# Steps of layer 3, the first image's seams and a row of constants, reordered in a fused vision and text block

## Chip, cores and metric

The kernel runs on one core of a Trainium2 chip. The metric is the device time of one execution in microseconds (us); less is better. The kernel before takes 343.38 us as the median of three runs (342.78 to 343.48).

## What is computed

The reference, cut to what matters. `B` is 8, an image has 256 rows of 256, and 77 rows of text are appended to its edge map, so a batch item has S = 333 tokens of 256 features.

```python
def tok(x, scharr):                       # (8, 3, 256, 256) -> (8, 256, 256)
    gray = einsum('bchw,c->bhw', x, GRAY)
    edges = conv(gray, scharr, SAME)      # two 3 x 3 filters
    return abs(edges).sum(channels) / 2

def attn(x, ...):                         # per item, along the tokens
    h = layernorm(x) * ln_g + ln_b
    mixed = depthwise_conv3(h) + mix_b
    u, x_state = tanh(mixed @ Wi + bi), tanh(mixed @ Wsin + bsin)
    decay, select = sigmoid(mixed @ Wd + bd), sigmoid(mixed @ Wsel + bsel)
    states = scan(decay * state + (1 - decay) * x_state)
    y, g = select * states @ Wso + bso, sigmoid(mixed @ Wg + bg)
    return x + (g * y + (1 - g) * u) @ Wout + bout

def ffn(x, k0, k1, k2, s0, s1, s2):       # k: booleans, read as +1 / -1
    h = 2 * relu(s0 * (concat(x, -x) @ w(k0)))    # 256 -> 1024
    h = 2 * relu(s1 * (h @ w(k1)))                # 1024 -> 1024
    return s2 * (h @ w(k2))                       # 1024 -> 256

h = concat(tok(x), txt)
h = h + attn(layernorm(h))
return h + ffn(layernorm(h))
```

## The kernel before

Each engine runs its own program in the order in which it is written, with semaphores between them. TensorE (PE) does all matrix products; ScalarE (ACT) the activations and the "high" halves; VectorE (DVE) the convolution taps, statistics, scan and "low" halves; GpSimd (POOL) only the reciprocal roots; SyncE (SP) issues most transfers.

The items are software pipelined. `step(b)` runs the three feed-forward layers of item b, the mixer of item b + 1, and tokens (edges, first normalization) of item b + 2. Steps 0 to 6 have a mixer (`mixer=True`); step 0 is written out with `first=True`, steps 1 to 4 are a loop of two, 5, 6 and 7 are written out. Step 7 has layers alone.

The feed-forward products are in float16. An activation is kept as a high half (`r1h`, made by ACT in `hidden_high`) and a low half (`r1l`, made by DVE in `hidden_low`), each 128 features x 333 tokens x 8 blocks; pair q of the four pairs of blocks is ready when DVE has counted `r1l_ok` up. Layer 3 takes blocks 0 to 5 (`early`) and 6 and 7 (`late`, pair 3, which is the last thing that layer 2 gives). For the two tiles of 128 image tokens the halves are the stationary operand (`layer3`, 8 x 2 products a tile, 256 columns each). For the 77 text tokens the weights are stationary and both halves stream (`layer3_text`, 2 x 8 products of 154 columns): the result stands transposed and in two halves, which ACT copies (`text_low_half`) and DVE adds (`sum_text`), and which PE transposes back (`text_to_tokens`). Then DVE writes the outputs (`finish`: tiles 0 and 1, then the text tile, `fin` 1 and 2), which frees the two banks of `LAYER3` = `Q[1]`; pair 1 of the next step's layer 1 waits for them, its first half for `fin` 1 and its second for `fin` 2. Between lie `transposes(norm2, ...)`, which turn the next item's second normalization for the next step's layer 1; from them ACT makes `x2h` (`x2_high`) and DVE `x2l` (`x2_low`).

The preamble does item 0's convolution on PE, as row products with band matrices (`conv_rows(n, c, j, dx)`, channel c, block j of 128 rows) and a product for the row beyond the block's edge (`conv_seam(n, c, j)`), whose operand two transfers bring (`seam_rows[0]`). ACT takes the absolute values (`edge_fold_block(j, c)`), counted in `first_abs`; DVE adds the channels (`tokens_first`) and goes on to the first normalization. `keep_busy(count)` multiplies a zero tile. A row of 277 constants (18 taps, 3 scales, 256 of `bout`) is loaded to one partition and spread over 128 by products with a column of ones: once the taps, once all.

## Time and profile before

| | us |
|---|---|
| median of three runs | 343.38 (342.78 to 343.48) |
| the profiled execution's own time | 343.24 |
| its span, first to last instruction | 341.4 |
| outside the span | 1.84 |
| PE busy | 335.2 |
| DVE busy | 270.0 |
| ACT busy | 154.5 |

The granted clock of TensorE is 1.000 over the whole span. Busy time of PE counts products that overlap; where the next one starts is the better measure, and the rows below give starts.

### The profile page before, as it was taken

The page shows a single profiled execution, that of the slowest core. Times are in us where ns is not written, and L with a number is a line of the kernel's source. Part 1 is how long each engine was busy: PE and PEld are TensorE (multiplying, and loading weights), DVE is VectorE, ACT ScalarE, POOL GpSimd, SP SyncE. Part 2 cuts the span into 40 slices and gives each one's busy share as a digit, 9 for nine tenths or more (in the row PEclk, how much of TensorE's full clock was granted, in tenths as well). Part 3 has the DMA queues.
Part 4 walks back from the last instruction along what each step waited for, and adds up shares of the span by engine and source line. Part 5 has one row for each costly group of instructions (what it writes and reads, how often), then busy time and mean ns, then how long its engine had stood idle before and what let it go on. Part 6 is the DMA issues. An engine that isn't in the chain of part 4 may idle for free.

```text
span 341.4 us, 6007 instructions
## 1 busy us (share of the span) xinstructions
PE 335.2 (98%) x2228; PEld 239.0 (70%) x2228; DVE 270.0 (79%) x588; ACT 154.5 (45%) x270; POOL 28.5 (8%) x45
## 2 busy tenths in 40 slices
PE   8989999999999999999999999999999999999996
PEld 6856766686666866777666866777666875777665
DVE  5699799989998899979998899979998875625122
ACT  5577665358513663057522664047622545034110
POOL 5110300021001100101001100001001100000000
PEclk9999999999999999999999999999999999999999
DMA  6940050001500123001500023001200010001001
GB/s 195 320 114 9 1 154 11 2 1 42 163 2 0 41 63 102 2 0 41 155 8 0 17 86 102 0 0 43 71 2 0 2 40 2 0 3 40 2 0 40
DMA packets 15516, 16.00 MB, mean 47 GB/s; under 512 B 2358, under 2 KB 13715, under 8 KB 15495
## 3 DMA queue, kind: packets, MB, share of 16 engines
q1 hardware_dynamic: 14948, 15.37, 14.4%
q10 hardware_dynamic: 547, 0.35, 0.4%
q8 instruction: 13, 0.21, 0.3%
q14 instruction: 8, 0.07, 0.1%
HBM read 9.82 MB, written 2.73 MB: 37 GB/s over the span
## 4 chain that ended last, share of the span: by engine, by line
PE 92%; DVE 5%; POOL 1%; issue 1%; ACT 0%; DVEq 0%; POOLq 0%
PE psQ L1200 24%; PE psQ L1201 24%; PE psQ L1253 6%; PE psA L1124 5%; PE psB L1193 5%; PE psB L1124 5%; PE psQ L1209 3%; PE psA L1088 2%; PE psB L1131 2%; PE psQ L1264 2%; PE psQ L1113 2%; PE psA L1183 2%; PE psB L1135 1%; PE psB L1200 1%; PE psB L1201 1%; PE psQ L1281 1%
## 5 line engine op out<-in xcount | busy, mean ns | idle before, releaser
L1200 PE MATMUL psQ<-r0h,w 128*128 128x333 f16 x512 | 145.7, 304 | 0.0
L1201 PE MATMUL psQ<-r0l,w 128*128 128x333 f16 x512 | 145.7, 304 | 0.0
L513 ACT ACTIVATE r<-psQ 128x666 f16<-128x666 f32 x32 | 23.2, 724 | 106.3 <-PE psQ L1201 106.2
L1200 PEld LDWEIGHTS psQ<-r0h,w 128*128 128x128 f16 x512 | 49.4, 97 | 26.2 <-issue 3.2
L697 DVE SCALAR_TENSOR_TENSOR edge<-gray,taps,edge 128x512 f32<-128x512 f32 x96 | 67.1, 745 | 0.2
L1201 PEld LDWEIGHTS psQ<-r0l,w 128*128 128x128 f16 x512 | 49.5, 97 | 23.2
L857 DVE SCALAR_TENSOR_TENSOR r<-psQ,r 128x666 f16<-128x666 f32 x32 | 27.3, 853 | 31.4 <-ACT r L513 31.4
L1253 PE MATMUL psQ<-w,r 128*128 128x256 f16 x224 | 26.7, 273 | 0.0
L421 POOL TENSOR_TENSOR rs<-var,neg_half 128x3 f32<-128x3 f32 x8 | 9.5, 1187 | 205.8 <-DVE var L833 205.8
L1253 PEld LDWEIGHTS psQ<-w,r 128*128 128x128 f16 x224 | 21.6, 98 | 2.9
L857 DVE SCALAR_TENSOR_TENSOR r0l<-psQ,r0h 128x666 f16<-128x666 f32 x24 | 20.3, 850 | 3.5 <-ACT r0h L513 3.5
L513 ACT ACTIVATE r0h<-psQ 128x666 f16<-128x666 f32 x24 | 17.4, 727 | 8.8 <-PE psQ L1201 6.5
L417 POOL TENSOR_TENSOR rs<-var,neg_half 128x3 f32<-128x3 f32 x16 | 14.5, 919 | 63.4 <-DVE var L746 63.4
L1124 PE MATMUL psB<-mixT,w_in 128*128 128x333 f32 x64 | 19.5, 444 | 0.0
L1193 PE MATMUL psB<-w_out,zT 128*128 128x256 f32 (+1 forms) x84 | 19.3, 379 | 0.0
L1124 PE MATMUL psA<-mixT,w_in 128*128 128x333 f32 x60 | 18.9, 455 | 0.0
L1200 PE MATMUL psQ<-x2h,w 128*128 128x333 f16 x64 | 18.5, 305 | 0.0
L1201 PE MATMUL psQ<-x2l,w 128*128 128x333 f16 x64 | 18.5, 304 | 0.0
L1193 PEld LDWEIGHTS psB<-w_out,zT 128*128 128x128 f32 (+1 forms) x84 | 14.7, 176 | 3.0
L1124 PEld LDWEIGHTS psB<-mixT,w_in 128*128 128x128 f32 x64 | 12.0, 189 | 6.1 <-issue 0.5
L1124 PEld LDWEIGHTS psA<-mixT,w_in 128*128 128x128 f32 x60 | 10.8, 190 | 5.8 <-issue 1.6
L509 ACT ACTIVATE x2h<-psA,sgn 128x333 f16<-128x333 f32 x16 | 7.8, 537 | 14.2 <-PE psA L1088 14.2
(149 smaller groups left out, 485.9 us busy)
## 6 DMA issues: line engine op xcount, KB each, us to landing
img<-in_x_dram SPq DMA_DIRECT2D x7, 768.0 KB, 5.0
gray<-gray SPq DMA_DIRECT2D x12, 225.8 KB
out_dram<-outb SPq DMA_DIRECT2D x7, 256.0 KB
k_raw<-in_L_ffn_k_dram SPq DMA_DIRECT2D x1, 1024.0 KB, 6.2
w_in<-in_w_pack_dram SPq DMA_DIRECT2D x1, 704.0 KB, 7.6
h<-in_txt_dram SPq DMA_DIRECT2D x8, 77.0 KB
out_dram<-outb SPq DMA_DIRECT2D x7, 77.0 KB
img<-in_x_dram SPq DMA_DIRECT2D x4, 128.0 KB, 3.2
```

Of the source, the lines that this page charges most:

```text
L417: nc.gpsimd.tensor_tensor(rs1[:, form], var1[:, form], neg_half[:], ALU.pow).then_inc(pow1.sem, 1)
L421: nc.gpsimd.tensor_tensor(rs2[:], var2[:], neg_half[:], ALU.pow).then_inc(pow2.sem, 1)
L509: act_fn(x2h[:, f, 0:S], A[:, f, 0:S], ACT.Copy, scale=sgn[:, 0:1]).then_inc(x2h_ok.sem, 1)
L513: act_fn(dst[:, 2 * q:2 * q + 2, 0:S], src[:, :, 0:S], ACT.Relu).then_inc(done.sem, 1)
L697: V.scalar_tensor_tensor(edge[c][:], gray[:, par, dy, :, dx:dx + D], taps[:, tap:tap + 1], edge[c][:], ALU.mult, ALU.add).then_inc(edge_ac ...
L857: V.scalar_tensor_tensor(dst[:, 2 * q:2 * q + 2, 0:S], src[:, :, 0:S], 0.0, high[:, 2 * q:2 * q + 2, 0:S], ALU.max, ALU.subtract).then_inc ...
L1124: last = mm(dst, w[:, k, f * P:(f + 1) * P], mixT[:, k], start=(k == 0), stop=(k == NF - 1))
L1193: last = mm(Bk[0:rows, t // 2, (t % 2) * D:(t % 2 + 1) * D], lhs, w_out[:, k], start=(k == 0 and t != 1), stop=(k == NF - 1), skip_group_c ...
L1200: mm(dst, lhs, high[:, k, 0:S], start=first, stop=False)
L1201: return mm(dst, lhs, low[:, k, 0:S], start=False, stop=last)
L1209: last = mm(LAYER1[0][:, m, 0:S], w0[:, k, m * P:(m + 1) * P], part[:, k, 0:S], start=(part is x2h and k == 0), stop=(part is x2l and k == ...
L1253: last = mm(dst, half[:, k, t * P:(t + 1) * P], w2[:, k], start=(k == 0 and part == 0 and t != 1), stop=(k == NH - 1 and part == 1), skip_ ...
```

## The change

Four edits.

1. In steps with a mixer, layer 3 on PE goes in another order: tile 0's early blocks, the text's early blocks, the text's late blocks, the transposes, tile 1's early blocks, both tiles' late blocks. In step 0 the transposes come behind tile 1's early blocks. Before, it was both tiles' early blocks, the transposes, all of the text, the late blocks.
2. ACT copies the text's low half ahead of `x2_high`; DVE adds the text's halves behind the statistics and ahead of the variance and `x2_low`. Before, both came behind the `x2` halves.
3. In item 0's convolution the seams of block 0 come ahead of channel 1's rows of block 1; item 1's first rows go block by block, each behind its own wait.
4. The whole row of constants comes to 128 partitions by one broadcast transfer on SP, ahead of the load of image 1; PE's product with 277 columns and ACT's copy of it go, and PE has `keep_busy(6)` where it had `keep_busy(3)`.

The number of products of layer 3 and of the convolution is unchanged.

```diff
+            sp.dma_start(rows_all[:], row_pack.partition_broadcast(P)).then_inc(ld_rows, 16)
             load_image(1, 1)
...
 # ACT, step and first_step
                 if mixer:
+                    text_low_half(b)
                     x2_high(n)
-                    text_low_half(b)
...
-            act.wait_ge(rows_psum, 2)
-            act_fn(rows_all[:], Bk[:, 1, 0:row_width], ACT.Copy).then_inc(rows_set, 1)
...
 # DVE, step
                 if tokens:
+                    norm1_stats(t)
+                if mixer:
+                    sum_text(b)
+                if tokens:
                     tokens_variance(t)
                 if mixer:
                     x2_low(n)
-                    sum_text(b)
...
-            dve.wait_ge(rows_set, 1)
+            dve.wait_ge(ld_rows, 16)
...
 # PE, step
-                    layer3(b, early)
-                    transposes(norm2, norm2_ok, n, pe_t2)
+                    layer3(b, (0,), early)
+                    layer3_text(b, early)
                     wait(pe, r1l_ok, b, NPAIR)
-                    layer3_text(b)
-                    layer3(b, late)
+                    layer3_text(b, late)
+                    if not first:
+                        transposes(norm2, norm2_ok, n, pe_t2)
+                    layer3(b, (1,), early)
+                    if first:
+                        transposes(norm2, norm2_ok, n, pe_t2)
+                    layer3(b, range(2), late)
                     text_to_tokens(b)
...
-            mm(Bk[:, 1, 0:row_width], ones[:], rows_one[:], start=True, stop=True).then_inc(rows_psum, 1)
-            keep_busy(3)
+            keep_busy(6)
...
+            pe.wait_ge(seam_w_set, 2)
+            pe.wait_ge(seam_rows[0], 32)
+            for c in range(2):
+                conv_seam(0, c, 0)
             for dx in range(3):
                 conv_rows(0, 1, 1, dx)
-            pe.wait_ge(seam_w_set, 2)
-            pe.wait_ge(seam_rows[0], 32)
+            for c in range(2):
+                conv_seam(0, c, 1)
+            wait(pe, gray_sum, 1, 2)
             for j in range(2):
-                for c in range(2):
-                    conv_seam(0, c, j)
-            wait(pe, gray_sum, 1, 2)
-            pe.wait_ge(first_abs, 3)
-            for dx in range(3):
-                for j in range(2):
+                pe.wait_ge(first_abs, 2 * j + 1)
+                for dx in range(3):
                     conv_rows(1, 0, j, dx)
```

PE's instructions in the preamble (L1113 of before and L1115 of the change are `conv_rows`, L1116 and L1118 `conv_seam`). Before:

```order
L1113 MATMUL psQ<-gray,band 128x256 [waits band_set] x3
L1113 MATMUL psQ<-gray,band 128x256 x3
L1116 MATMUL psQ<-seam,seam_w 128x256 [waits seam_rows0,seam_w_set]
L1116 MATMUL psQ<-seam,seam_w 128x256 x3
L1113 MATMUL psQ<-gray,band 128x256 [waits first_abs,gray_sum]
```

The change:

```order
L1115 MATMUL psQ<-gray,band 128x256 [waits band_set] x3
L1118 MATMUL psQ<-seam,seam_w 128x256 [waits seam_rows0,seam_w_set]
L1118 MATMUL psQ<-seam,seam_w 128x256
L1115 MATMUL psQ<-gray,band 128x256 x3
L1118 MATMUL psQ<-seam,seam_w 128x256 x2
L1115 MATMUL psQ<-gray,band 128x256 [waits first_abs,gray_sum]
```

Two of the four seam products have moved ahead of three row products, and with them the wait for the seam transfers. Each of these products is two instructions in the trace.

PE's instructions in layer 3 of the loop's first step (L1253 and L1255 are `layer3`, L1264 and L1266 `layer3_text`, L1088 and L1090 the transposes, L1272 and L1275 `text_to_tokens`, L1209 and L1211 the next step's layer 1). Before:

```order
L1253 MATMUL psQ<-w,r 128x256 [waits r1l_ok,w_ready2]
L1253 MATMUL psQ<-w,r 128x256 x23
L1088 MATMUL psA<-identw,norm 128x128 [waits norm2_ok]
...
L1264 MATMUL psQ<-r,w 128x154 [waits r1l_ok]
L1264 MATMUL psQ<-r,w 128x154 x15
L1253 MATMUL psQ<-w,r 128x256 x8
L1272 MATMUL psQ<-identw,textT 77x128 [waits text_sum]
```

The change:

```order
L1255 MATMUL psQ<-w,r 128x256 [waits r1l_ok,w_ready2]
L1255 MATMUL psQ<-w,r 128x256 x11
L1266 MATMUL psQ<-r,w 128x154 x12
L1266 MATMUL psQ<-r,w 128x154 [waits r1l_ok]
L1266 MATMUL psQ<-r,w 128x154 x3
L1090 MATMUL psA<-identw,norm 128x128 [waits norm2_ok]
...
L1255 MATMUL psQ<-w,r 128x256 x20
L1275 MATMUL psQ<-identw,textT 77x128 [waits text_sum]
```

The wait for the last pair of low halves (`r1l_ok`) stood behind 24 products and 6 transposes and stands behind 12 and 12 products now; behind the last text product there were 8 products ahead of L1272, and there are 6 transposes and 20 products ahead of L1275.

DVE's instructions at the same place (L869 and L868 are `sum_text`, L851 and L850 `x2_low`, L874 and L873 the first of `finish`). Before:

```order
L740 BN_STATS st<-h 128x6
...
L745 TENSOR_SCALAR var<-mom 128x3 [waits ln1]
L746 TENSOR_SCALAR var<-mom 128x3
L851 SCALAR_TENSOR_TENSOR x2l<-psA,sgn,x2h 128x333 [waits x2h_ok] x2
L869 TENSOR_TENSOR textT<-psQ,textL 128x154 [waits text_lo]
L750 SCALAR_TENSOR_TENSOR nmr<-mom,rs 128x3 [waits pow1]
...
L874 SCALAR_TENSOR_TENSOR outb<-psQ,s_all,h 128x512 [waits pe_f3]
```

The change:

```order
L739 BN_STATS st<-h 128x6
L868 TENSOR_TENSOR textT<-psQ,textL 128x154 [waits text_lo]
...
L744 TENSOR_SCALAR var<-mom 128x3 [waits ln1]
L745 TENSOR_SCALAR var<-mom 128x3
L850 SCALAR_TENSOR_TENSOR x2l<-psA,sgn,x2h 128x333 [waits x2h_ok] x2
L749 SCALAR_TENSOR_TENSOR nmr<-mom,rs 128x3 [waits pow1]
...
L873 SCALAR_TENSOR_TENSOR outb<-psQ,s_all,h 128x512 [waits pe_f3]
```

The sum of the text's halves has moved from behind `x2_low` to right behind the last statistics.

## Rows read from the trace of the kernel before

**Rows 1.** The page, part 1: busy us, share of span, instructions.

```profile
PE 335.2 (98%) x2228; PEld 239.0 (70%) x2228; DVE 270.0 (79%) x588; ACT 154.5 (45%) x270; POOL 28.5 (8%) x45
```

**Rows 2.** The waits: who waited for whom; us in total, times, longest.

```profile
PEld psQ L1272 <- DVE textT L869: 1.7, 7, 0.6
```

**Rows 3.** Timeline of the preamble: start, duration, engine, instructions [idle before <- releaser].

```profile
8.20 3.43 PEld L1113 LDWEIGHTS psQ<-gray,band 128*128 128x128 f32 x16
11.65 1.70 PEld L1116 LDWEIGHTS psQ<-seam,seam_w 128*128 128x128 f32 x8
...
6.78 0.82 SPq L334 DMA_DIRECT2D seam<-gray  x1
...
12.50 1.68 ACT L463 ACTIVATE edge_abs<-psQ 128x256 f32<-128x256 f32 x4 [3.56 <-PE psQ L1116]
...
14.57 0.39 DVE L714 TENSOR_TENSOR h<-edge_abs 128x256 f32<-128x256 f32 x1
14.69 2.37 ACT L583 ACTIVATE w<-k_raw,w_aff 128x1024 f16<-128x1024 uint8 x2 [0.52 <-DMA k_raw<-in_L_ffn_k_dram]
...
17.36 0.60 ACT L591 ACTIVATE norm<-h,nmr,rs 128x256 f32<-128x256 f32 x1 [0.30 <-DVE nmr L750]
...
18.27 1.22 DVE L846 TENSOR_TENSOR w<-k_raw 128x1024 f16<-128x1024 uint8 x1
```

**Rows 4.** Stretches: PE, PEld, DVE, ACT, POOL busy, granted clock, DMA share, GB/s.

```profile
6.00:7.00 1.00, 1.00 (x4) 0.83 (x3) 0.93 (x4) 1.00 (x4) 0.31 (x1) 1.00 1.09 386
8.00:9.00 1.00, 1.00 (x6) 0.89 (x5) 0.93 (x4) 0.63 (x1) 0.00 (x0) 1.00 0.02 6
```

**Rows 5.** Timeline of layer 3 in step 1.

```profile
110.84 2.64 PEld L1253 LDWEIGHTS psQ<-w,r 128*128 128x128 f16 x24
...
112.21 0.85 DVE L857 SCALAR_TENSOR_TENSOR r<-psQ,r 128x666 f16<-128x666 f32 x1
...
113.60 0.74 PE L1088 MATMUL psA<-identw,norm 128*128 128x128 f32 x6
...
114.18 1.25 PE L1264 MATMUL psQ<-r,w 128*128 128x154 f16 x16
...
115.26 1.03 PE L1253 MATMUL psQ<-w,r 128*128 128x256 f16 x8
...
115.84 0.31 DVE L869 TENSOR_TENSOR textT<-psQ,textL 128x154 f32<-128x154 f32 x1
...
116.20 0.21 PEld L1272 LDWEIGHTS psQ<-identw,textT 128*77 128x77 f32 x2 [0.18 <-DVE textT L869]
...
116.48 0.73 PE L1209 MATMUL psQ<-x2h,w 128*128 128x333 f16 x4
...
117.00 0.47 DVE L878 SCALAR_TENSOR_TENSOR outb<-psQ,s_all,h 77x256 f32<-77x256 f32 x1
```

**Rows 6.** Timeline of layer 3 in step 0.

```profile
71.81 2.78 PE L1253 MATMUL psQ<-w,r 128*128 128x256 f16 x24
...
72.77 0.85 DVE L857 SCALAR_TENSOR_TENSOR r<-psQ,r 128x666 f16<-128x666 f32 x1 [0.54 <-ACT r L513]
...
74.43 0.74 PE L1088 MATMUL psA<-identw,norm 128*128 128x128 f32 x6
...
75.14 0.97 ACT L509 ACTIVATE x2h<-psA,sgn 128x333 f16<-128x333 f32 x2 [0.41 <-PE psA L1088]
...
76.14 1.03 DVE L851 SCALAR_TENSOR_TENSOR x2l<-psA,sgn,x2h 128x333 f16<-128x333 f32 x2
...
77.73 0.73 PE L1209 MATMUL psQ<-x2h,w 128*128 128x333 f16 x4
...
78.05 0.47 DVE L878 SCALAR_TENSOR_TENSOR outb<-psQ,s_all,h 77x256 f32<-77x256 f32 x1
```

**Rows 7.** Timeline of layer 3 in step 6.

```profile
304.94 2.78 PE L1253 MATMUL psQ<-w,r 128*128 128x256 f16 x24
...
305.90 0.85 DVE L857 SCALAR_TENSOR_TENSOR r<-psQ,r 128x666 f16<-128x666 f32 x1 [3.68 <-ACT r L513]
```

More of the change, by code:

```diff
@@ L96, in early_fusion_kernel @@
         w_at, w_width = spans(W_PARTS)
-        rows_one = sb("rows_one", [1, row_width])
+        rows_one = sb("rows_one", [1, 18])
         ones = sb("ones", [1, P])
@@ L203, in early_fusion_kernel @@
         rows_psum = sem("rows_psum")
-        rows_set = sem("rows_set")
+        ld_rows = sem("ld_rows")
         ld_taps3 = sem("ld_taps3")
@@ L355, in step @@
                 store(b)
-            sp.dma_start(rows_one[:], row_pack.unsqueeze(0)).then_inc(ld_row, 16)
+            sp.dma_start(rows_one[:], row_pack[0:18].unsqueeze(0)).then_inc(ld_row, 16)
             for j in range(2):
@@ L543, in first_step @@
                 normalize2(1, 1)
+                text_low_half(0)
                 x2_high(1)
-                text_low_half(0)
                 normalize(2, 0)
@@ L890, in tokens_variance @@
             def tokens_variance(n):
-                norm1_stats(n)
                 moments(n, ln1, st1, mom1)
@@ L929, in first_step @@
                 tokens_done(2)
+                norm1_stats(2)
+                sum_text(0)
                 tokens_variance(2)
                 x2_low(1)
-                sum_text(0)
                 norm1_bias(2, 0)
@@ L1245, in layer2, with layer3 @@
                 last.then_inc(pe_f2.sem, 1)
-            def layer3(n, ks):
-                for t in range(2):
+            def layer3(n, tiles, ks):
+                for t in tiles:
                     dst = LAYER3[:, 0, t * D:(t + 1) * D]
@@ L1257, in layer3, with layer3_text @@
                     last.then_inc(pe_f3.sem, 1)
-            def layer3_text(n):
+            def layer3_text(n, ks):
                 for f in range(NF):
                     dst = LAYER3[:, 1, f * D:f * D + 2 * TXT]
-                    for k in range(NH):
+                    for k in ks:
                         last = mm(dst, w2[:, k, f * P:(f + 1) * P], r1[:, :, k, 2 * P:S],
                                   start=(k == 0 and f == 0), stop=(k == NH - 1), skip_group_check=True)
-                last.then_inc(pe_text.sem, 1)
+                if ks[-1] == NH - 1:
+                    last.then_inc(pe_text.sem, 1)
             def text_to_tokens(n):
@@ L1332, in _ @@
             pe.wait_ge(ld_row, 16)
-            mm(Bk[:, 0, 0:18], ones[:], rows_one[:, 0:18], start=True, stop=True).then_inc(rows_psum, 1)
-            mm(Bk[:, 1, 0:row_width], ones[:], rows_one[:], start=True, stop=True).then_inc(rows_psum, 1)
-            keep_busy(3)
+            mm(Bk[:, 0, 0:18], ones[:], rows_one[:], start=True, stop=True).then_inc(rows_psum, 1)
+            keep_busy(6)
             pe.wait_ge(first_gray, 1)
@@ L1349, in _ @@
                 conv_rows(0, 1, 0, dx)
+            pe.wait_ge(seam_w_set, 2)
+            pe.wait_ge(seam_rows[0], 32)
+            for c in range(2):
+                conv_seam(0, c, 0)
             for dx in range(3):
                 conv_rows(0, 1, 1, dx)
-            pe.wait_ge(seam_w_set, 2)
-            pe.wait_ge(seam_rows[0], 32)
+            for c in range(2):
+                conv_seam(0, c, 1)
+            wait(pe, gray_sum, 1, 2)
             for j in range(2):
-                for c in range(2):
-                    conv_seam(0, c, j)
-            wait(pe, gray_sum, 1, 2)
-            pe.wait_ge(first_abs, 3)
-            for dx in range(3):
-                for j in range(2):
+                pe.wait_ge(first_abs, 2 * j + 1)
+                for dx in range(3):
                     conv_rows(1, 0, j, dx)
-            pe.wait_ge(first_abs, 3)
             for dx in range(2):
```

## Prediction

> **What bounds the kernel now.** I read the page's busy times first: PE is busy 335.2 us of a span of 341.4 [rows 1]. So nearly all time is products issued one behind another, and a reordering that removes none of them can only win what PE loses in gaps. The chain of work that ended last says the same: it runs on PE, except in the preamble, where it passes through ACT, DVE and POOL, and once a step around layer 3. The waits then name the gap in the steps: seven times PE's next weight load, the text's transpose back (L1272), waits for DVE's sum of the text's halves, 1.7 us in total, 0.6 us of it once [rows 2]. Two places are left to price: the preamble [rows 3, 4] and the end of the steps 0 to 6 [rows 5 to 7].
>
> **What layer 3 costs PE before.** In step 0 the 24 early products run from 71.81 to the transposes at 74.43, 0.109 us each [rows 6]. In step 1 the six transposes take 113.60 to 114.18 (0.58), the 16 text products 114.18 to 115.26 (0.0675 each) [rows 5]; 8 late products are 0.87 at 0.109, two transposes 0.19 at a sixth of 0.58 each. Without a gap that is 2.62 + 0.58 + 1.08 + 0.87 + 0.19 = 5.34 us from the first layer 3 product to the next step's first (L1209). Step 1 began at 113.60 - 2.62 = 110.98 and reached L1209 at 116.48: 5.50, so 0.16 is lost [rows 5]. Step 0 took 77.73 - 71.81 = 5.92, so 0.58 is lost [rows 6]. The other five mixer steps look like step 1. All that the new order can win is 0.58 + 6 x 0.16 = 1.54 us, a little under the 1.7 of waits since a load is asked for ahead of its product.
>
> **Steps 1 to 5.** The text now waits for the last low halves behind 12 products of 0.109 and 12 of 0.0675: it wants to go on at 110.98 + 1.31 + 0.81 = 113.10, its weight load a little earlier. DVE's last low half (L857) ends at 112.21 + 0.85 = 113.06, and a semaphore takes some 0.05 more (L869 ends 116.15, L1272 starts 116.20) [rows 5], so 113.11. Before, this wait had a microsecond of slack, hidden by the 12 products of tile 1 and the transposes; that cover is moved behind it. The load goes some 0.08 late. In L1272 a load about 0.15 late cost 0.16, so I take 0.10 for the new wait. What comes then: four text products, transposes, 20 products. The text's sum is wanted some 2.2 us behind the last text product and is long done, so the 0.16 goes. Net 0.16 - 0.10 = 0.06 a step, 0.30 over five. The bounds are 0.16 (the new wait hides in the load's lead) and 0 (it costs as much as the old one).
>
> There is one more limit. DVE's outputs free the banks that pair 1 of layer 1 overwrites. Before, the second output (L878) ended at 117.47, 2.21 behind the late products' start at 115.26, and pair 1's second half wanted its load at 116.48 + 8 x 0.1425 + 0.28 - 0.14 = 117.76. Now the late products start 0.10 later, at 115.36, L878 ends at 117.57 with the semaphore at 117.62, and the load is wanted at 117.70. It fits by under 0.1, so nothing larger than my 0.06 to 0.16 could be kept. Moving DVE's sum (0.31) ahead of the variance delays the normalization's scale by as much; ACT and `x2_low` have it to spare, since PE wants `x2l` only 0.57 behind L1209.
>
> **Step 0.** No new wait: the low half ends at 72.77 + 0.85 = 73.62, 1.81 behind the start, and is wanted at 2.12 [rows 6]. But here the transposes stand behind tile 1's early products, at 71.81 + 1.31 + 0.81 + 0.27 + 1.31 = 75.51 instead of 74.43. ACT's `x2h` starts 0.71 behind the transposes (74.43 to 75.14), so at 76.22, and DVE's `x2l` half of that pair's 0.97 and a handover later, at about 76.79 instead of 76.14 [rows 6]. From there to the end of the second output DVE needed 76.14 to 78.52, 2.38 us, now less the text's sum that has moved ahead, at most its 0.31: 78.86 or later, with the semaphore 78.91. PE, with no gap, would be at L1209 at 77.15 and want that bank's load at 77.15 + 1.28 = 78.43. It waits 0.48 or more. So of 0.58 at most 0.10 is left: the stall changes its place, from the text's sum to `fin`. I take 0, since DVE's instructions overlap by a little and the one taken out shortens the row by less than its length; the upper bound is 0.58, if DVE should be done earlier.
>
> **Step 6.** The low half ends at 306.75, 1.81 behind 304.94 [rows 7], so no new wait, and DVE has no third item to serve. It keeps its 0.16. Step 7 has no such order and is unchanged.
>
> **Preamble, the seams.** PE's loads go one every (11.65 - 8.20) / 16 = 0.216 us [rows 3]. Three row products, six instructions, now stand behind block 0's seams, which begin at 11.65 - 1.29 = 10.36. ACT began the absolute values 0.85 behind the first seam (12.50), 0.42 each [rows 3]. Block 0's two now end at 11.21 + 0.84 = 12.05 instead of 13.34. Block 1's seams stay where they were, and its two end at 14.18 as before. DVE's sum for block 1 (L714) started at 14.57, since DVE was still at block 0, 1.23 behind 13.34 [rows 3]. Now block 0 is through at 12.05 + 1.23 = 13.28, and DVE starts block 1 at 14.22: 0.35 earlier. The chain behind it to step 0's first product has no fixed point I can find: DVE's and POOL's work moves with it; ACT's text normalization (17.36) moves up to the end of the weight conversions, 14.69 + 2.37 = 17.06, 0.30 earlier, and image tokens were the later ones; DVE's `w0` conversion (18.27), next on the chain, moves by 0.35 [rows 3]. I take 0.35.
>
> **Preamble, the constants.** PE loses a 277-column product and gets three more zero products; both lie ahead of the first gray block, for which PE waits anyway, so 0. ACT's copy and its 0.4 us go, hidden as well. The broadcast is 128 x 277 x 4 bytes, 142 KB; at the 386 GB/s that the engines reached at 6 to 7 us it is 0.37 us, and one more issue of about 0.4 us on SP ahead of image 1, the text and nothing else that is not behind a wait: the seam transfer at 6.78 waits for DVE's gray sum [rows 3]. The DMA engines' share is 0.02 at 8 to 9 us [rows 4]: all earlier loads are through, the next weights only start then. The 0.37 falls into that hole and `k1`, for which ACT waits until 14.69, is not later. So 0.
>
> The Trainium skill, in "DMA: Bandwidth & Descriptors" under "Queues, rings and completion order", says that each DMA engine takes the descriptors of one ring in order; by that alone everything behind the broadcast on SP's queue lands later, `k1` too. The trace agrees with the order but shows the queue run empty in between, so the rule's result is a rival and not the sum.
>
> **The sum.** 0.35 + 0 + 5 x 0.06 + 0.16 = 0.81 us off the profiled execution's 343.24 (span 341.4 and 1.84 around it): 342.43. The median of the runs lies 0.14 above that execution, so the median should be 342.6. A difference of 0.2% is 0.7 us, about what a measurement of this kernel can tell from no change; the forecast is only just beyond it.
>
> **Rivals.**
> - The broadcast pushes `k1` by its 0.37: conversions end at 17.43, the text's normalization at 18.03 instead of 17.96, and the preamble keeps at most 0.14. For it: the engines are full but for that hole. Against: the hole [rows 4]. Total 0.6, median 342.8, no change that can be told.
> - The boundary gives back everything: the new wait costs 0.16 in steps 1 to 5, and step 6's gain goes to `fin`. For it: both fit by less than 0.1. Total 0.35, median 343.0, no change.
> - The waits cost nothing: 6 x 0.16 + 0.35 = 1.3, median 342.1; with step 0's 0.58 too, 341.5. For it: a load is asked for ahead. Against: step 0's arithmetic.
> - Slower, by one mechanism: the seam transfers. PE now wants both at 10.36 instead of 11.65, issued at about 6.78 and taking 0.82 to issue [rows 3]. Each microsecond past 10.36 holds PE's rows and block 1's seams. Block 1's sum then starts at 14.22 plus the delay, so so from 0.35 on the preamble loses, from 0.81 on the whole sum is gone, and a landing at 11.65, the latest that before allows, with 0.37 more for the broadcast, gives 1.66 of delay: 1.66 - 0.81 = 0.85 us slower than before, 344.2. Against it: the 6 GB/s in 8 to 9 us [rows 4] are 6 KB, just these two transfers of 3 KB, so the data had moved by 9.
>
> **Chances.** The likeliest case 0.45 (its own range 342.3 to 342.9, two thirds of it beyond 0.2%), the broadcast 0.17, all given back 0.12, nothing lost 0.15, the seams late or something like it 0.11. Faster by over 0.2%: 0.30 + 0.15 and a little of the broadcast's case, 0.47. Slower 0.11, the rest 0.42. The range for 8 in 10 goes from the full recovery, 341.5, to a seam delay of half its bound, 343.6.
>
> **What the changed profile would show.** Right: the block 1 sum on DVE near 14.2, step 0's first product 0.35 earlier; no wait of the text's transpose for its sum; a new wait of PE's text product for DVE's low half of under 0.1, five times; one of about 0.5 in step 0 for the output; layer 3 to L1209 in about 5.44 us in steps 1 to 5. Wrong: seam loads behind 10.4, `k1`'s conversion behind 14.7, or a step boundary of 5.34 or of over 5.5. What would make the forecast wrong is above all the new wait's price, since it counts five times, and any fixed point in the preamble's chain that I have missed.

## The result and the profile after

The changed kernel takes 342.62 us (median of 15 runs, 341.39 to 343.10) where the kernel before took 343.22 beside it (15 runs, 342.68 to 344.18): a difference of 0.60 us or 0.17% between the medians. The ratio estimated from all the runs is 0.9974, 95% interval [0.9965, 0.9983], so the gain is small but clear of 1. The profiled execution took 342.41 us (span 340.6) against 343.24 (span 341.4), 0.83 less, where the sum of the forecast had 0.81. The total came out as forecast, but by luck and not by the forecast's terms, as the rows show.

The page of the changed kernel, part 1, answers to [rows 1]. PE is busy 1.7 us less.

```profile
PE 333.5 (98%) x2232; PEld 238.9 (70%) x2232; DVE 269.6 (79%) x588; ACT 154.0 (45%) x269; POOL 28.7 (8%) x45
```

The waits of PE's weight loads no longer have the row of [rows 2]. In its place stand two waits for the outputs that free the banks of the next step's layer 1 (columns: what waited, for what, us in total, times, the longest):

```profile
PEld psQ L1202 <- DVE outb L873: 0.5, 1, 0.5
PEld psQ L1202 <- DVE outb L877: 0.3, 1, 0.3
```

Layer 3 of step 1 in the timeline of the changed kernel (start, duration, engine, instructions, count; in brackets the idle time before and what ended it), which answers to [rows 5]. Twelve products of tile 0 start at 111.05, the next step's first product follows at 116.46: 5.41 us, where it was 5.50. The sum `textT` is ready at 114.34 and PE wants it near 116.2.

```profile
111.05 1.47 PE L1255 MATMUL psQ<-w,r 128*128 128x256 f16 x12
...
112.28 0.85 DVE L856 SCALAR_TENSOR_TENSOR r<-psQ,r 128x666 f16<-128x666 f32 x1
112.36 1.28 PE L1266 MATMUL psQ<-r,w 128*128 128x154 f16 x16
...
113.48 0.73 PE L1090 MATMUL psA<-identw,norm 128*128 128x128 f32 x6
...
114.04 0.30 DVE L868 TENSOR_TENSOR textT<-psQ,textL 128x154 f32<-128x154 f32 x1
114.05 2.35 PE L1255 MATMUL psQ<-w,r 128*128 128x256 f16 x20
...
116.24 0.38 PE L1275 MATMUL psQ<-identw,textT 128*77 128x128 f32 x2
...
116.46 0.73 PE L1211 MATMUL psQ<-x2h,w 128*128 128x333 f16 x4
```

Step 0 of the changed kernel, the answer to [rows 6]. L1211 comes 5.38 behind 72.01 instead of 5.92, but `x2_low` starts at 77.00, and the outputs behind it hold PE for 0.48 and 0.28 (the first output, L873, and the second, L877).

```profile
72.01 1.47 PE L1255 MATMUL psQ<-w,r 128*128 128x256 f16 x12
...
75.72 0.74 PE L1090 MATMUL psA<-identw,norm 128*128 128x128 f32 x6
...
77.00 1.04 DVE L850 SCALAR_TENSOR_TENSOR x2l<-psA,sgn,x2h 128x333 f16<-128x333 f32 x2 [0.52 <-ACT x2h L510]
...
77.39 0.73 PE L1211 MATMUL psQ<-x2h,w 128*128 128x333 f16 x4
...
78.03 0.74 DVE L873 SCALAR_TENSOR_TENSOR outb<-psQ,s_all,h 128x512 f32<-128x512 f32 x1
...
78.82 0.10 PEld L1202 LDWEIGHTS psQ<-x2h,w 128*128 128x128 f16 x1 [0.48 <-DVE outb L873]
...
79.21 0.10 PEld L1202 LDWEIGHTS psQ<-x2h,w 128*128 128x128 f16 x1 [0.28 <-DVE outb L877]
```

The preamble of the changed kernel answers to [rows 3]. Block 1's sum (L713) starts at 14.60, 0.03 later than before, not 0.35 earlier: gray waited for a load of the image until 7.35 (6.27 in the kernel before), and ACT's `k1` conversion (L584) starts at 15.60 instead of 14.69.

```profile
7.35 0.43 DVE L680 SCALAR_TENSOR_TENSOR gray<-img,gray_b 128x256 f32<-128x256 f32 x1 [1.16 <-DMA img<-in_x_dram]
...
7.83 3.30 PE L1115 MATMUL psQ<-gray,band 128*128 128x256 f32 x14 [1.30 <-DVE gray L680]
...
10.75 0.84 PEld L1118 LDWEIGHTS psQ<-seam,seam_w 128*128 128x128 f32 x4
...
14.60 0.42 DVE L713 TENSOR_TENSOR h<-edge_abs 128x256 f32<-128x256 f32 x1
...
15.60 2.37 ACT L584 ACTIVATE w<-k_raw,w_aff 128x1024 f16<-128x1024 uint8 x2 [1.03 <-DMA k_raw<-in_L_ffn_k_dram]
...
17.87 0.59 ACT L592 ACTIVATE norm<-h,nmr,rs 128x256 f32<-128x256 f32 x1
...
18.51 0.20 PEld L1090 LDWEIGHTS psA<-identw,norm 78*128 78x128 f32 x2 [0.15 <-ACT norm L592]
```

The last two rows are what the late `k1` does: ACT comes to the text's normalization at 17.87 (17.36 before), and PE's transposes of the text wait for it. From block 1's sum to ACT's first `mixT` it is 4.30 us (14.60 to 18.90), where the kernel before takes 4.13 (14.57 to 18.70).

Counted by the first layer 3 product of each step, against [rows 5 to 7] and their like, PE is 0.20 late at step 0 (72.01 against 71.81) and 0.76 early at step 7 (332.37 against 333.13). So the seven mixer steps gave 0.96: 0.13 (step 0), 0.09, 0.33 (step 2), 0.10, 0.08, 0.10 and 0.13 (step 6). The preamble took 0.20: 0.03 up to block 1's sum, 0.17 behind it, by `k1`. In every run whose layer 3 was not touched, the distance from layer 3's first product to the next step's first comes back within 0.01 us. What varies from one execution to the next is the preamble: step 0's layer 3 starts anywhere from 71.72 to 72.82 in all of them but one, which is told below (zero products early). So one profile is enough to read a step, while the preamble needs medians.

### The profile page after: what moved, and what is told of

Same layout as the page of the kernel before. It is cut to its first block, busy times and chain, and to the rows that moved or that the text cites. A ratio compares the mean times of both kernels' runs of the same rounds, so it can differ in the third digit from the quotient of the medians.

```text
span 340.6 us, 6015 instructions
## 1 busy us (share of the span) xinstructions
PE 333.5 (98%) x2232; PEld 238.9 (70%) x2232; DVE 269.6 (79%) x588; ACT 154.0 (45%) x269; POOL 28.7 (8%) x45
## 4 chain that ended last, share of the span: by engine, by line
PE 89%; DVE 5%; DMA 2%; issue 1%; POOL 1%; SPq 1%; ACT 1%; DVEq 0%; POOLq 0%
PE psQ L1202 24%; PE psQ L1203 24%; PE psQ L1255 7%; PE psA L1126 5%; PE psB L1195 5%; PE psB L1126 5%; PE psA L1090 3%; PE psQ L1211 2%; PE psB L1133 2%; PE psQ L1266 2%; DMA img<-in_x_dram 2%; PE psA L1185 2%; PE psB L1137 1%; PE psB L1203 1%; PE psB L1202 1%; PE psQ L1284 1%
## 5 line engine op out<-in xcount | busy, mean ns | idle before, releaser
L1255 PE MATMUL psQ<-w,r 128*128 128x256 f16 x224 | 26.9, 272 | 0.0
L1255 PEld LDWEIGHTS psQ<-w,r 128*128 128x128 f16 x224 | 21.6, 98 | 2.9
L454 ACT ACTIVATE edge_abs<-edge 128x512 f32<-128x512 f32 x12 | 7.5, 629 | 13.1 <-DVE edge L696 12.9
```

Of the source, the lines that this page charges most:

```text
L454: act_fn(edge_abs[c][:], edge[c][:], ACT.Abs).then_inc(edge_abs_ok.sem, 1)
L1255: last = mm(dst, half[:, k, t * P:(t + 1) * P], w2[:, k], start=(k == 0 and part == 0 and t != 1), stop=(k == NH - 1 and part == 1), skip_ ...
```

## The experiments

"The distance" below is the one from layer 3's first product to the next step's first (L1209 or L1211).

**Layer 3 alone.** The kernel before with the new order in layer 3 on PE, ACT and DVE, nothing of the preamble.

```
+                    layer3(b, (0,), early)
+                    layer3_text(b, early)
+                    wait(pe, r1l_ok, b, NPAIR)
+                    layer3_text(b, late)
+                    if not first:
+                        transposes(norm2, norm2_ok, n, pe_t2)
...
```

> Only the first two edits: layer 3's order on TensorE and the text's copy and sum ahead on ACT and DVE. If the step boundaries give what the trace of the change shows, seven mixer steps take 0.96 us less in all (0.13, 0.09, 0.33, 0.10, 0.08, 0.10, 0.13), with the first layer 3 product of step 0 at 71.81 as before: ratio 0.9972. If the 0.33 of step 2 was a chance of one execution and not the loop's return hidden behind the new order, it is 0.09 there and 0.7 in all, ratio 0.998.

Measured: 342.37 us against 343.47, ratio 0.9967 [0.9954, 0.9980]. The distances are those of the changed kernel, so all of the gain that the traces and medians can show is here.

**The rows back.** The changed kernel with the 277 constants spread by a product again: layer 3 and the seams are left.

```
+            mm(Bk[:, 1, 0:row_width], ones[:], rows_one[:], start=True, stop=True)
+            act_fn(rows_all[:], Bk[:, 1, 0:row_width], ACT.Copy)
-            keep_busy(6)
+            keep_busy(3)
-            sp.dma_start(rows_all[:], row_pack.partition_broadcast(P))
```

> The change with its fourth edit undone: the row of constants is spread by TensorE's 277-column product and ACT's copy again, and there is no broadcast transfer. Theory A, the broadcast holds up image 0's last block although it is issued behind it: DVE's last gray product starts near 6.27 us as before instead of 7.35, nothing waits over 1 us for image 0's second block, the seams' 0.35 us come out, step 0's first layer 3 product starts near 71.46 (71.81 before, 72.01 in the change), and the time is 0.96 + 0.35 = 1.3 us below before, about 342.0. Theory B, the late block was a chance of that execution or comes from something else: the block is late here as often as in the change, and the time is that of the change, 0.6 below before.

Measured: 342.46 against 343.47, 0.9971 [0.9957, 0.9986], not to be told from layer 3 alone or from the whole change (0.9974). As far as medians can say, the broadcast costs nothing. The trace bears out neither theory whole: the second gray block is in time (6.32), as the first theory has it, but step 0's layer 3 starts at 72.14 and not at 71.46.

**The broadcast alone, and the seams alone,** each on the kernel before.

> Only the fourth edit: the broadcast transfer instead of the product and the copy. Theory A (the broadcast shares the engines with image 0's last block, though behind it in the queue): the block lands about 1.1 us later, everything behind the second gray block with it, up to 1.1 us slower (344.3), less what later waits absorb (the weights' load, issued behind the seam transfer, was waited for 0.5 us). Theory B (it is harmless): same time as before within 0.1 us.

> Only the third edit: block 0's seams ahead. By the forecast: DVE's sum for block 1 near 14.22 instead of 14.57 and everything behind it 0.35 us earlier, ratio 0.999. Rival: the seam transfers land later than 10.36 and TensorE waits for them, or the chain has another fixed point (the weights' load for which ACT waits until 14.69), and nothing comes out.

Measured: the broadcast 343.18, 0.9992 [0.9981, 1.0004]; the seams 343.30, 0.9993 [0.9983, 1.0003]. Neither can be told from nothing. With the seams alone block 1's sum was at 15.12, not near 14.22, in a kernel whose PE was slow until 9.3 us (below). In the profiled execution with the broadcast the gray of block 1's last load started at 6.36, so the broadcast does not always bring the late load of 7.35 above. It may do so at times: of the eight kernels with the broadcast, two have that gray late (7.35 and 7.56), and of the six without it none (6.27 to 6.59).

The execution with the broadcast alone shows two things. First, its preamble is the earliest of the first six (block 1's sum at 13.97), yet step 0's layer 3 starts at 71.72, only 0.09 ahead of the kernel before. From DVE's first `mixT` (18.89) to there it took 52.83 us; the kernel before and the changed kernel took 52.4 (from 19.41 and 19.61). The ACT rows say where 0.46 went (ACT, broadcast alone):

```profile
22.64 0.63 ACT L440 ACTIVATE gray_a<-img 128x512 f32<-128x512 f32 x1 [1.19 <-DMA img<-in_x_dram]
23.29 0.54 ACT L490 ACTIVATE dec<-psB,cols 64x333 f32<-64x333 f32 x1
```

ACT takes image 2's gray ahead of step 0's gates (`gray_first(2, 0)` in front of `gate_state(0)`), and image 2 lands at 22.6. An earlier preamble does not pass that point.

Second, PE's speed in the first ten microseconds. The granted clock stands at 1.00 in these rows, but the weight loads of the gray products are 0.43 us apart and then 0.216. The run with the zero products early, below, has the same loads at a granted clock of 0.50 from 17.5 to 21.7 us, 0.43 apart, and at 1.00 from 22.1 on, 0.216 apart. So the spacing of 0.43 is that of 1.2 GHz, though the row says 1.00. The windows count them, first for the broadcast alone, then for the rows back (stretch, length, PEld busy and loads, granted clock, DMA share, GB/s):

```profile
7.00:8.00 1.00, 0.89 (x6) 1.00 1.09 385
```

```profile
7.00:8.00 1.00, 0.82 (x4) 1.00 0.52 177
8.00:9.00 1.00, 0.82 (x3) 1.00 0.11 39
```

Read load by load, the spacing halves at 8.0, 8.5, 9.3, 9.3 and 9.9 us in the five kernels that spread the constants by a product ahead of the zero products. In the eight with the broadcast and six zero products it is at 5.8, 5.9, 6.0 and 7.3, and in the four others somewhere in or before an idle stretch of PE that ends at 6.8, 6.9, 7.0 and 8.0. One microsecond at the lower rate is 0.5 us of PE's work, where PE is what waits. The Trainium skill, in "TensorE: Matmul & The Clock Gate", Part 1, says that the point of the change differs from run to run of one kernel. The traces agree in part: with one execution for each kernel, both groups scatter by 1.5 us or more, but they meet only at 8.0.

**Six zero products early, no broadcast.** This was to tell whether the zero products or the transfer bring the earlier rise.

```
-            mm(Bk[:, 1, 0:row_width], ones[:], rows_one[:], start=True, stop=True)
-            keep_busy(3)
+            keep_busy(6)
...
+            mm(Bk[:, 1, 0:row_width], ones[:], rows_one[:], start=True, stop=True)
             for dx in range(3):
                 conv_rows(0, 1, 0, dx)
```

> The changed kernel without its broadcast transfer: the row of 277 constants is spread by a product again, but six zero products stand where the change has them (three stood behind the spreading product before), and the spreading product stands behind the first block's products for channel 0. Theory A (what TensorE computes in the first microseconds sets when its granted clock rises: full arrays of zeros in an unbroken row make it early, one-partition products do not count much): weight loads change from some 0.43 us to 0.22 us apart at about 6 us, as in the changed kernel (5.8) and in the broadcast alone (6.4). Theory B (the broadcast itself, or chance): the change comes at 8 to 9.3 us, as in the four kernels with the old row of products. By both, layer 3 of every step as in the changed kernel (5.38 to 5.41 us from its first product to the next step's first). Theory C (the broadcast made the last blue block late, 7.35 us in the changed kernel's profiled execution): that gray product starts at 6.3 to 6.6 us here.

Measured: 350.41 us, 7 us more than the kernel before (343.40 beside it). The spacing halved between 8.0 and 8.4. That speaks against theory A's 6 us and is what theory B had, but B holds both the broadcast and chance, and this is one execution, so the cause of the earlier rise stays open. The last load's gray came at 6.59, as theory C has it, but so it does in most kernels with the broadcast. What the edit cost is the better finding. ACT's queue (its instructions, the DMA queues from 15 to 15.5 us, PE, and the windows with PE, PEld, DVE, ACT, POOL, clock, DMA share, GB/s):

```profile
10.52 0.40 ACT L615 ACTIVATE rows_all<-psB 128x277 f32<-128x277 f32 x1 [3.26 <-PE psB L1355]
10.58 0.80 ACTq L618 DMA_DIRECT2D seam<-gray  x1
```

```profile
q1 hardware_dynamic: 70, 0.20, 101.9%
q10 hardware_dynamic: 6, 0.00, 2.1%
```

```profile
16.06 2.04 PE L1119 MATMUL psQ<-seam,seam_w 128*128 128x256 f32 x4 [4.08 <-DMA seam<-gray]
```

```profile
15.00:16.00 1.00, 0.00 (x0) 0.00 (x0) 0.00 (x0) 0.00 (x0) 0.00 (x0) 0.57 0.74 280
16.00:17.00 1.00, 0.94 (x2) 0.84 (x3) 0.00 (x0) 0.00 (x0) 0.00 (x0) 0.50 0.17 34
...
22.00:23.00 1.00, 1.00 (x6) 0.87 (x6) 0.31 (x1) 0.73 (x2) 0.00 (x0) 1.00 0.39 139
```

ACT's copy waited for the moved product and held the 3 KB seam transfer behind it: issued at 10.58 (6.72 in the kernel before), now behind SP's `k0`, `k1` and the 704 KB of `w_in`, issued from 7.96 on. ACT's own queue (q10) moves its six packets only between 15.0 and 15.5 (none are there from 10.5 to 15), when SP's load is nearly through, and PE stood idle for 4.08 us. Then its clock was granted at 0.50 until 22, that is 1.2 GHz, and what PE did in these six microseconds took double. This is the forecast's slower rival, the late seam, made real by another edit: its mechanism is right, and its price was too low. The rival counts the delay less 0.81: with PE's seam product at 16.06 instead of 10.36 that is 4.9 us slower. It left the clock out. The Trainium skill, in "DMA: Bandwidth & Descriptors" under "Issuing engines are not separate DMA queues", says that transfers issued by different engines run on the same 16 DMA engines and interleave with each other. The trace agrees with the first: both queues' packets use the same engines. It does not bear out the second here, since none of the small transfer's packets went between those of the large ones for over 4 us, and the measurement decides.

**PE's loop written out,** in the kernel before. Step 2 of the kernel before had lost 0.23 more than its neighbours (5.73 against 5.50).

```
-            with pe.Fori(1, B - 3, 2) as b0:
-                for k in range(2):
-                    step(b0 + k)
+            for b in range(1, B - 3):
+                step(b)
```

> The kernel before with TensorE's loop over steps 1 to 4 written out. Theory A (the 0.23 us by which step 2's layer 3 is longer than that of its neighbours, 5.73 against 5.50 us, is the loop's return, which hides only while TensorE has a queue of work and is laid bare by the wait for textT just ahead of it): 5.50 us in step 2 as in the others. Theory B (chance, or another engine): 5.73 stays. By both the other steps keep 5.50.

Measured: 5.50 in step 2 (150.73 to 156.23) and in its neighbours. First the weight loads in the kernel before, then in this one:

```profile
154.94 0.21 PEld L1272 LDWEIGHTS psQ<-identw,textT 128*77 128x77 f32 x2 [0.18 <-DVE textT L869]
155.44 0.40 PEld L1209 LDWEIGHTS psQ<-x2h,w 128*128 128x128 f16 x4 [0.29 <-issue]
```

```profile
155.95 0.21 PEld L1272 LDWEIGHTS psQ<-identw,textT 128*77 128x77 f32 x2 [0.18 <-DVE textT L869]
156.12 0.49 PEld L1209 LDWEIGHTS psQ<-x2h,w 128*128 128x128 f16 x4
```

So the 0.23 was the return of the loop. With the wait for `textT` gone, the return is free in the changed kernel (5.41 in step 2). The likely reason, argued and not shown by itself: the sequencer can jump back unseen only while PE has work queued, and the wait had emptied the queue two transposes before the loop's end. The whole run was not faster (343.96), because its preamble was a microsecond later (72.82 at step 0).

**PE's order alone.** The changed kernel with ACT's and DVE's order as before.

```
-                    text_low_half(b)
                     x2_high(n)
+                    text_low_half(b)
```

and in the same way `sum_text` behind `x2_low` on DVE.

> The changed kernel with ScalarE's and VectorE's rows as before (x2_high ahead of text_low_half, tokens_variance and x2_low ahead of sum_text): TensorE's order alone. Theory A (TensorE's order carries the gain of steps 1 to 6, where the second transposes end at 114.07 us of the changed trace, x2_low would be through at some 115.7 and the sum at 116.0, just ahead of the closing transposes at 116.13; in step 0, whose second transposes stand last, the sum falls behind x2_high and x2_low): distance from layer 3's first product to the next step's first 5.41 to 5.5 us in steps 1 to 6, and about 6.3 us in step 0 against 5.38, with a wait for textT of some 0.9 us there. Theory B (the sum has to stand early on DVE and ACT in every step): 5.5 us or more in steps 1 to 6 with a wait for textT in each.

Measured: 5.41, 5.53, 5.41, 5.41, 5.41 and 5.38 in steps 1 to 6 and 6.59 in step 0; in all 343.30, no gain left (one run). Step 2 has 0.12 of the loop's return back: there the sum is ready at 155.40, only 0.1 ahead of PE's load of it, which fits the reason given above. Step 0, from ACT's and DVE's side:

```profile
76.36 0.97 ACT L510 ACTIVATE x2h<-psA,sgn 128x333 f16<-128x333 f32 x2 [1.50 <-PE psA L1089]
...
77.88 0.31 DVE L868 TENSOR_TENSOR textT<-psQ,textL 128x154 f32<-128x154 f32 x1
...
78.24 0.21 PEld L1274 LDWEIGHTS psQ<-identw,textT 128*77 128x77 f32 x2 [1.27 <-DVE textT L868]
```

In steps 1 to 6 the order on PE carries most of the gain, 0.68 of 0.83 us, and step 0 loses 0.66. The order on ACT and DVE is needed where the second transposes stand late: there `x2_high` and `x2_low` would hold the sum up by the whole of them.

**The transposes ahead of the late text products,** in steps 1 to 6 of the changed kernel.

```
                     layer3_text(b, early)
+                    if not first:
+                        transposes(norm2, norm2_ok, n, pe_t2)
                     wait(pe, r1l_ok, b, NPAIR)
                     layer3_text(b, late)
-                    if not first:
-                        transposes(norm2, norm2_ok, n, pe_t2)
```

> The changed kernel with the six second transposes ahead of the text's late products in steps 1 to 6. Theory A (the 0.07 us by which a changed step is longer than its 5.34 us of products is the text's late products waiting for the last low half): the distance from layer 3's first product to the next step's first falls from 5.41 to 5.34 to 5.36 us in steps 1 to 5, and the text's 16 products show 1.25 us, or two pieces without a wait; 0.3 us in all if fin does not take it. Theory B (the 0.07 us is something else in the row of products, for instance the turn from transposes back to products): stays 5.41. Rival of A on the other side: the sum of the text comes 0.6 us later and the closing transposes wait for it again: 5.41 or more with a wait for textT. Step 0 keeps 5.38.

Measured: 5.37 to 5.38 in all six steps. Its step 1 on PE:

```profile
112.76 0.98 PE L1266 MATMUL psQ<-r,w 128*128 128x154 f16 x12
113.58 0.73 PE L1090 MATMUL psA<-identw,norm 128*128 128x128 f32 x6
114.15 0.44 PE L1266 MATMUL psQ<-r,w 128*128 128x154 f16 x4
114.43 2.35 PE L1255 MATMUL psQ<-w,r 128*128 128x256 f16 x20
116.61 0.38 PE L1275 MATMUL psQ<-identw,textT 128*77 128x128 f32 x2
116.83 0.59 PE L1211 MATMUL psQ<-x2h,w 128*128 128x333 f16 x3
```

No wait is left in it, and it still takes 5.38. So the row of products without a gap is 5.38 and not the 5.34 of the forecast (the two closing transposes take 0.22, not 0.19, for one), and the new wait for the last low half costs 0.03 a step.

**Step 0 like the other steps,** its second transposes ahead of tile 1's early products.

```
-                    if not first:
-                        transposes(norm2, norm2_ok, n, pe_t2)
+                    transposes(norm2, norm2_ok, n, pe_t2)
                     layer3(b, (1,), early)
-                    if first:
-                        transposes(norm2, norm2_ok, n, pe_t2)
```

> The changed kernel with step 0 in the order of the other steps: its second transposes ahead of tile 1's early products. norm2 of step 1 is complete at about 74.93 us and the row of products in front ends at 74.6. Theory A (step 0's gain is bounded by fin, the waits of the next step's layer 1 for the bank that finish reads): the distance from layer 3's first product to the next step's first rises from 5.38 to some 5.7 to 5.8 us, the waits for outb in step 1's layer 1 shrink by as much, and step 1's layer 3 starts within 0.1 us of where it does in the changed kernel relative to step 0's (39.04 us apart). Theory B (the waits for outb cost nothing of their own): step 1 comes 0.3 to 0.4 us later.

Measured: the distance rises to 5.57, and step 1's layer 3 comes 38.82 behind step 0's instead of 39.04. Step 0 in this kernel:

```profile
75.26 2.35 PE L1255 MATMUL psQ<-w,r 128*128 128x256 f16 x20
...
76.47 1.03 DVE L850 SCALAR_TENSOR_TENSOR x2l<-psA,sgn,x2h 128x333 f16<-128x333 f32 x2
...
77.64 0.75 DVE L873 SCALAR_TENSOR_TENSOR outb<-psQ,s_all,h 128x512 f32<-128x512 f32 x1
77.66 0.73 PE L1211 MATMUL psQ<-x2h,w 128*128 128x333 f16 x4
```

Both theories missed: PE loses 0.19 more ahead of L1211, but `x2l` starts at 76.47 - 72.09 = 4.38 behind the first product instead of 4.99, the outputs follow, and the two waits for `outb`, 0.76 together, are gone. L1211 to step 1's layer 3 is 33.25 us, as before the change; in the later steps it is 33.24.

**Image 2's gray behind the gates,** with the broadcast alone.

```
-            gray_first(2, 0)
             gate_state(0)
             gate_u(0)
             gate_g(0)
+            gray_first(2, 0)
```

> The broadcast alone on the kernel before, and ScalarE's first part of image 2's gray moved behind the first gates. Theory A (the image's landing at some 22.6 us holds the gates back whenever the preamble is early): if block 1's sum comes before 14.5 us again, the distance from mixT to step 0's first layer 3 product is 52.4 us, as in the kernel before, not 52.8 as in the broadcast alone, dec starts as soon as its products end and the wait for the image stands at the gray instead. Theory B (the 0.46 us has another cause, a wait for weights or for DVE): 52.8 again. If block 1's sum comes later than 14.5 us, this run tells nothing and shows 52.4.

Measured: block 1's sum at 14.56 and 52.39 us from `mixT` to layer 3, the case that tells nothing. The time was 343.25 (one run).

**The two orders of layer 3 together, and image 2's gray behind the gates on top.**

> The changed kernel with the second transposes ahead of the text's late products in steps 1 to 6 (0.03 us a step in the run of that alone) and ahead of tile 1's early products in step 0 as well (0.22 us in the run of that alone). Theory A (the two add): step 0's first layer 3 product to step 1's 38.82 us, the further steps 38.62 us, 0.4 us in all: 342.2 us where the changed kernel has 342.6. Theory B (the time of fin or of the last step takes it back): 342.6. The preamble's spread is about as large as the difference.

> The kernel of the run with the two orders of layer 3, and image 2's gray behind the first gates on ScalarE. Theory A (an early preamble loses up to 0.46 us at image 2's landing): the median comes 0 to 0.4 us below that of the run without the move, since a part of the executions have an early preamble. Theory B (the executions with an early preamble are few, or the gray, now later, delays something of step 0): no difference, or 0.1 us above.

Measured: with the two orders 342.20 us, 0.9970 [0.9958, 0.9982] to the kernel before (343.21 beside it); with the gray moved as well 341.97, 0.9961 [0.9948, 0.9974]. The orders add as expected (38.81 from step 0's layer 3 to step 1's, 38.62 to 38.63 for the later steps). The gray's part, 0.23, is within the spread of the preamble. In the profiled execution of the second, the gates start as soon as PE has their products, 0.1 ahead of the end that image 2's gray would have by its landing at 22.6:

```profile
23.18 0.54 ACT L490 ACTIVATE dec<-psB,cols 64x333 f32<-64x333 f32 x1 [1.28 <-PE psB L1121]
```

This is the fastest version measured, ahead of the changed kernel's 0.9974 by the point estimate, with overlapping intervals.

**The seams' transfers, read over the traces above.** Six of the kernels have the changed kernel's orders and transfers up to the end of item 0's convolution. Their profiled executions (us; the wait is that of PE's first seam product for the seam transfer):

| kernel | gray of the last load | PE's seam load | PE's wait | block 1's sum |
|---|---|---|---|---|
| the changed kernel | 7.35 | 10.75 | none | 14.60 |
| transposes ahead | 7.56 | 10.96 | none | 14.81 |
| step 0 alike | 6.35 | 11.05 | 0.95 | 14.80 |
| PE's order alone | 6.13 | 10.91 | 0.56 | 14.65 |
| two orders | 6.17 | 10.93 | 1.02 | 14.68 |
| two orders, gray moved | 6.46 | 10.69 | 0.45 | 14.43 |

In all four whose gray was in time, PE waited for the seams' rows. The rows of the kernel with the two orders, and its window that answers to [rows 4]:

```profile
10.96 1.10 PE L1118 MATMUL psQ<-seam,seam_w 128*128 128x256 f32 x4 [1.02 <-DMA seam<-gray]
...
15.82 2.37 ACT L584 ACTIVATE w<-k_raw,w_aff 128x1024 f16<-128x1024 uint8 x2 [1.18 <-DMA k_raw<-in_L_ffn_k_dram]
```

```profile
8.00:9.00 1.00, 1.00 (x6) 0.87 (x6) 0.93 (x4) 0.00 (x0) 0.00 (x0) 1.00 0.75 245
```

The hole of [rows 4], a DMA share of 0.02 from 8 to 9 us, is filled (0.75): with the broadcast ahead of it, image 1 is still being loaded there (ACT waits for it until 10.27, and until 8.31 in the kernel before). ACT's six seam packets had all started by 8.4 in the kernel before (issued at 6.72), and here four of the six start only after 8.6 (issued at 6.62). `k1` was issued 0.09 earlier than before (8.30 against 8.39) and is waited for until 15.82 instead of 14.69. The two kernels with the new seam order and no broadcast (rows back, seams alone) show no such wait, but their PE was also slower up to 9.3 us, so how much of the wait is the later landing and how much PE's earlier arrival is not separated.

## Why the forecast's total was right and its terms were not

- **Steps 1 to 5, five times 0.06.** The wait for `textT` goes, a smaller wait for the low half comes: right, as the rows and the run without a wait show. Both sizes were off. The old loss was 5.50 - 5.38 = 0.12 and not 0.16, the new wait costs 0.03 and not 0.10, so a step gains 0.09. The five give 0.70 and not 0.30, mostly by the next point.
- **Step 2.** The forecast said that the other five mixer steps look like step 1. Step 2 did not: it had 0.23 more, the loop's return laid bare by the wait. It was there to be read in the trace of before, and is the largest single item of the gain.
- **Step 0, 0.** The stall changes its place, from the text's sum to the outputs: right. But the 0.48 that was worked out was for the second output's bank, where the trace shows 0.28; the 0.48 of the trace is a wait for the first output, which the forecast did not have, and that the two figures agree is chance. PE reached L1211 0.54 earlier and lost 0.41 of it behind (33.66 us to step 1's layer 3, 33.25 before), so 0.13 was left, a little over the 0.10 allowed. That the changed order is itself the cause, and that the common order would be worth 0.22 more, I had not seen.
- **Step 6, 0.16.** 0.13, by the same wrong count of the ungapped products.
- **The seams, 0.35.** The step that failed is the claim that this gain reaches step 0. Within the preamble the arithmetic holds: from the restart of the row of gray products to block 1's sum, the changed kernel takes 6.77 us (7.83 to 14.60) and the broadcast alone, without the new seam order, 7.14 (6.83 to 13.97), which is 0.37. But the forecast wanted PE's seam loads at 10.36, and they stand at 10.69 to 11.05 in all six executions of this preamble: in two the last gray was late, in four PE waited 0.45 to 1.02 for the seam transfer. Block 1's sum was never earlier than 14.43. And 0.35 is smaller than what the landing of the first image's loads and the moment of PE's rise in rate do to the preamble from one execution to the next. The medians show -0.17 us for the seams alone and +0.09 on top of layer 3 (342.46 against 342.37), nothing in either. And "no fixed point I can find" was wrong twice: `k1` holds ACT's text normalization, and image 2 lands at 22.6 and ACT waits for it ahead of the gates.
- **The constants, 0.** Zero in the medians, but not because nothing happens. The hole that was to take the broadcast was read in the trace of before, and with the broadcast it is filled (0.75 from 8 to 9 us in the broadcast alone too). And PE's rate seems to rise over a microsecond earlier. The work put ahead of PE's first real product was counted by its duration, and what it does to the clock was left out.
- **The rivals.** Both that touch the transfers came, in part. The broadcast's: `k1` is waited for until 15.60 in the changed kernel (0.91 late; its issue was 1.08 late behind the late gray) and until 15.82 with the two orders, where its issue was not late at all. Where it passes some 15.5, PE's text transposes wait for ACT, by 0.15 in the changed kernel, 0.29 with the two orders and 0.33 with the transposes ahead; in the five other kernels with the broadcast they do not. The slower rival, the late seams: not in the profiled execution of the changed kernel, whose seam load at 10.75 follows the row products without a wait, since the late gray had held these back, but in four of the six executions of the same preamble, by up to 1.02. Its price of 0.85 us slower did not come: block 1's sum stood between 14.43 and 14.80 there, 14.57 before, as PE, faster early, had the time to spare. In the run with the zero products early, where an edit delayed the transfer itself, late seams cost 7 us, as PE's clock fell in the wait.

So layer 3 gave 0.96 where 0.46 was forecast, and the preamble took 0.20 (in the medians: nothing that can be told) where 0.35 was to be gained. The two errors cancel, and that they do is luck.

What stays open: whether the six zero products, the absence of the one-partition product or the broadcast itself makes PE's rate rise earlier; how the seams' wait divides between the transfer's delay and PE's earlier arrival; and how often an execution's preamble is early enough for image 2's load to cost more than 0.1, which only one trace shows.

## What to carry to other kernels

Where a wait is removed, look at what PE's sequencer has to do just behind it: here a loop's return was free once the wait ahead of it was gone. When a group is moved behind another, follow the outputs of the engine that serves it to the bank that the next step wants, as in step 0, where the exception cost more than the stall it avoided. A gap in the DMA queues, read before a change, is not there any more once the change puts a transfer ahead of it. A gain in a preamble of loads counts only up to the next load that somebody waits for, and one profile cannot measure it.

## What the runs showed of the hardware

- A 3 KB transfer issued by ACT at 10.58 us, behind SP's weight loads (`k0`, `k1` and 704 KB of `w_in`, issued from 7.96 on), moved its packets only after 15.0 us, though it has a queue of its own (q10, six packets; one execution).
- With a broadcast of 138.5 KB put ahead of image 1 in SP's queue, the DMA share from 8 to 9 us was 0.75, where it was 0.02, and ACT's wait for `k1`, issued 0.09 earlier, ended 1.13 later (kernel before and two orders, one execution each).
- After some 4.1 us of idleness PE worked at a granted clock of 0.50, 1.2 GHz, from 16 to 22 us, with the gray products' weight loads 0.43 us apart, and 0.216 at 1.00 behind it.
- The return of PE's loop cost 0.23 us just behind a wait and nothing once the wait was gone.
- At the start of the kernel before, the same weight loads stood 0.43 us apart and 0.216 from 8.0 us on, while the granted clock in the rows was 1.00 all the time. The spacing tells the rate there, the clock row does not.
